# Set-up of a gated cross-attention on row halves of the matrix array, half of the input turned inside the attention loop

**Profiler page.** The page is one execution under the profiler, slowest core; times in us unless marked ns, Lnnn a source line. Parts: engine busy times, 40 slices in busy tenths (PEclk is TensorE's granted clock), DMA queues, the critical chain, the costliest instruction groups (busy, mean ns, idle before and its releaser), DMA issues.

```text
span 347.0 us, 9327 instructions
## 1 busy us (share of the span) xinstructions
PE 320.5 (92%) x2915; PEld 257.2 (74%) x2915; DVE 259.5 (75%) x725; ACT 217.2 (63%) x851; POOL 155.7 (45%) x139
## 2 busy tenths in 40 slices
PE   3999999899999999999999759999999999999990
PEld 3898766677778888887887548777778888878850
DVE  2699753788989999988986628899995755757451
ACT  1368478998888999999951127868644444444420
POOL 8153021333544544444443202457874746556452
PEclk9999999899999999999999969999999999999997
DMA  5960150224232341514153454666434343433200
GB/s 180 362 234 1 31 213 0 81 77 135 65 121 71 113 127 58 160 40 153 31 184 126 136 132 145 191 223 186 152 108 159 128 161 115 153 115 127 83 12 0
DMA packets 26675, 42.40 MB, mean 122 GB/s; under 512 B 2985, under 2 KB 20997, under 8 KB 26501
## 3 DMA queue, kind: packets, MB, share of 16 engines
q1 hardware_dynamic: 20805, 34.69, 29.8%
q0 software_dynamic: 1872, 4.23, 3.5%
q10 hardware_dynamic: 3952, 2.89, 2.9%
HBM read 29.56 MB, written 6.34 MB: 103 GB/s over the span
## 4 chain that ended last, share of the span: by engine, by line
PE 69%; ACT 9%; DVE 9%; DMA 3%; issue 3%; ACTq 2%; POOL 2%; SPq 1%; DVEq 0%; POOLq 0%
PE ps L968 19%; PE ps L983 17%; PE ps L834 11%; PE ps L865 10%; ACT WALL L680 6%; PE ps L825 4%; DMA WALL<-in_x_dram 3%; PE ps L804 2%; PE ps L816 2%; DVE bst L1057 2%; ACT WALL L403 2%; PE ps L935 1%; ACTq L710 1%; ACT pth L664 1%; DVE WALL L1031 1%
## 5 line engine op out<-in xcount | busy, mean ns | idle before, releaser
L680 ACT ACTIVATE WALL<-ps,nb 128x77 f32<-128x77 f32 x256 | 78.9, 361 | 13.7 <-DVE nb L1169 13.7
L968 PE MATMUL ps<-fxh,WALL 128*128 128x128 f16 x528 | 82.2, 224 | 3.1 <-DVE fxl L1303 3.0
L734 ACT ACTIVATE hid<-ps,b1c 128x128 f32<-128x128 f32 x184 | 52.2, 372 | 48.4 <-PE ps L968 48.4
L600 POOL TENSOR_TENSOR hl<-hid,hh 128x1024 f16<-128x1024 f32 x22 | 46.7, 2124 | 60.7 <-DVE hh L1324 60.7
L983 PE MATMUL ps<-WALL,hh 128*128 x184 | 69.1, 380 | 0.8 <-DVE yo L1294 0.8
L583 POOL TENSOR_TENSOR WALL<-WALL,rz 128x1232 f32<-128x1232 f32 x16 | 36.0, 2248 | 68.2 <-DVE rz L1200 68.2
L680 ACT ACTIVATION_READ_ACCUMULATOR WALL<-ps,nb 128x1 f32 x256 | 62.1, 243 | 0.0
L968 PEld LDWEIGHTS ps<-fxh,WALL 128*128 x528 | 49.7, 100 | 12.6 <-issue 5.7
L983 PE MATMUL ps<-WALL,hl 128*128 x184 | 49.9, 273 | 0.0
L865 PE MATMUL ps<-WALL,xth 128*128 128x462 f16 (+1 forms) x192 | 48.5, 336 | 0.4 <-ACT WALL L680 0.4
L834 PE MATMUL ps<-vwh,pth 128*128 128x256 f16 x160 | 44.1, 276 | 0.0
(11 more groups left out here) (147 smaller groups left out, 677.7 us busy)
## 6 DMA issues: line engine op xcount, KB each, us to landing
stage<-in_L_ffn_w_dram SPq DMA_DIRECT2D x16, 1024.0 KB, 5.5
w1c<-WALL SPq DMA_DIRECT2D x13, 512.0 KB, 3.0
rr<-rowbuf SPq DMA_DIRECT2D x23, 130.0 KB, 2.1
WALL<-in_x_dram SPq DMA_DIRECT2D x4, 512.0 KB, 10.8
xr<-in_x_dram ACTq DMA_DIRECT2D x16, 128.0 KB, 2.1
WALL<-in_L_xattn_Wq_dram SPq DMA_DIRECT2D x1, 1024.0 KB, 9.7
WALL<-in_L_xattn_Wv_dram SPq DMA_DIRECT2D x1, 1024.0 KB, 10.8
WALL<-in_L_xattn_Wo_dram SPq DMA_DIRECT2D x1, 1024.0 KB, 12.4
```

Source lines behind the costliest of these rows:

```text
L600: pool.tensor_tensor(hl[:, par, :, :], hid[:, par, :, :], hh[:, par, :, :], ALU.subtract).then_inc(f_hl, 1)
L680: ins = act.activation(probs[:, par, h * KEYS:(h + 1) * KEYS], S[g][:, (h - h0) * KEYS:(h - h0 + 1) * KEYS], ACT.Exp, bias=nb[:, h:h + 1], ...
L734: ins = act.activation(hid[:, par, cc, :], ps[2 + 2 * par + g][:, c * P:(c + 1) * P], ACT.Gelu, bias=b1c[:, bass.ds(e * FC + cc, 1)], scal ...
L968: ins = pe.matmul(dst, w, r[:, par, k, :], start=(k == 0 and i == 0), stop=(k == DK - 1 and i == 2))
```

**Starting point.**

| what | value |
|---|---|
| time, median of 3 runs | 348.74 us |
| the profiled execution's own time | 348.69 us |
| its span in the profile | 347.0 us |
| granted TensorE clock, mean | 0.979 |
| PE busy | 320.5 us (92%) |
| DVE busy | 259.5 us (75%) |
| ACT busy | 217.2 us (63%) |
| POOL busy | 155.7 us (45%) |
| chain that ended last, by engine | PE 69%, ACT 9%, DVE 9%, DMA 3% |

**Computes.**

```python
xn = layernorm(x)                                   # x: (2, 1024, 256)
Q, K, V = heads(xn @ Wq), heads(ctx @ Wk), heads(ctx @ Wv)   # ctx: (2, 77, 256), 16 heads of 64
probs = softmax(Q @ K.T / sqrt(64)) * indicators    # (2, 16, 1024, 77)
x = x + tanh(g_attn) * (merge(probs @ V) @ Wo)
h = layernorm(x)
e = argmax(h @ wr + br)                             # one of 8 experts a row
x = x + tanh(g_ffn) * (gelu(h @ w1[e] + b1[e]) @ w2[e] + b2[e])
```

**Modification.**

`a` and VW are made per head, not per pair: the even head of a pair with rows 0 to 63 of the array, the odd one with rows 64 to 127, the two in turn and into different banks. The block-diagonal copy of K goes (`kbd`, 2464 elements a partition zeroed, becomes `kT`), and the columns of the probabilities are laid out with the 8 even heads first, each half padded to 640. ScalarE moves `k` and two of three `v` banks; V is scaled through a scaled copy of the context (`ctxV`). Only 8 of the 16 tiles of x are normalised and turned in the set-up. The other 8 are normalised by GpSimd at the head of steps 0 to 7 and turned in steps 1 to 8, in the free half of the third bank of the turned probabilities; their moments are taken in steps 0 and 1. The division is two GpSimd instructions with a signal each. TensorE runs 9 and then 2 matmuls of 512 columns on a dummy tile at the start, and the second half of x is loaded last. VW is six fills of b = 0, and four in step 0 and two in step 1 of b = 1. The core of the diff:

```diff
-    PK = 2 * KEYS
-    spans = [[(a, c * P - a * PK) for a in range(PAIRS) if -P < c * P - a * PK < PK] for c in range(KC)]
+    spans = [[(a, c % KCH * P - a * KEYS) for a in range(PAIRS) if -P < c % KCH * P - a * KEYS < KEYS]
+             for c in range(KC)]
+    VWC = [(j * KCH + c, min(2, KCH - c)) for c in range(0, KCH, 2) for j in range(2)]
...
-        NBD = PAIRS * B * 2 * KEYS
-        bd_all = early(0, NBD)
...
+        NKT = PAIRS * B * KEYS
+        kT = early(0, NKT).rearrange("p (a b k) -> p a b k", a=PAIRS, b=B)
+        wqT = early(0, PAIRS * D, NKT).rearrange("p (a d) -> p a d", a=PAIRS)
+        vb1 = early(1, PAIRS * WID)
...
+        ctxV = xr[:, :, :].rearrange("p r d -> p (r d)")[:, 0:DK * B * KEYS].rearrange("p (k m) -> p k m", k=DK)
+        warm = xt2[:, :, :].rearrange("p k m -> p (k m)").bitcast(F16)
...
-        VWF = KC // 2
-        VW_STEPS = {0: range(0, 3), 1: range(3, VWF)}
...
+        X0 = T // 2
+        GROUPS = [(0, X0), (X0, X0 + T // 4), (X0 + T // 4, T)]
+        BY_POOL = X0 // 2
         fills = [("ctxT", 0, "D")]
-        fills += [("k", g, "D") for g in range(NB)]
+        fills += [("k", g, "A") for g in range(NB)]
         fills += [("wqT", g, "A") for g in range(4)]
         fills += [("b1", 0, "A")]
-        fills += [("a", (b, k, g), "D") for b in range(B) for k in range(DK) for g in range(NB)]
-        fills += [("v", g, "D") for g in range(NB)]
-        fills += [("x", g, "D") for g in range(T // 2)]
-        fills += [("vw", (b, i), "D") for b in range(B - 1) for i in range(KC // 2)]
+        fills += [("a", (k, g, j), "D") for k in range(DK) for g in range(NB) for j in range(2)]
+        fills += [("v", g, "AD"[g % 2]) for g in range(NB)]
+        fills += [("vw", (0, i), "D") for i in range(2)]
+        fills += [("x", g, "D") for g in range(X0 // 2)]
+        fills += [("vw", (0, i), "D") for i in range(2, VWF)]
...
+        def a_place(n, of):
+            k, g, j = fills[n][1]
+            hs = heads_of(g)
+            return of[:, :, k, (j * PAIRS + hs.start) * KEYS:(j * PAIRS + hs.stop) * KEYS]
...
+        def v_parts(n):
+            g = fills[n][1]
+            pairs = heads_of(g).stop - heads_of(g).start
+            of = ps[n % 8][:, 0:pairs * B * KEYS].rearrange("p (a b k) -> p a b k", b=B, k=KEYS)
+            return [(vb[b][:, heads_of(g), OFF:OFF + KEYS], of[:, :, b, :]) for b in range(B)]
...
+            load_x(0)
             sp.dma_start(wv_s, wv.rearrange("(k p) n -> p k n", p=P)).then_inc(ld_wv, 16)
             sp.dma_start(wo_s, wo.rearrange("(a p) d -> p a d", p=P)).then_inc(ld_wo, 16)
+            load_x(1)
...
             def power(n):
-                h = slice((n - 1) * T // 2, n * T // 2)
+                h = slice(*GROUPS[n - 1])
...
+                for n, (t0, t1) in enumerate(GROUPS):
+                    if s == max(t0 - X0 - 2, 0) and n > 0:
+                        power(n + 1)
+                    if X0 + s == t0:
+                        pool.wait_ge(ln1_nr, n + 1)
+                if X0 + s < T:
+                    normal_x(X0 + s)
                 if has(s, 0):
                     pool.wait_ge(s_rz, s + 1)
-                    pv = probs[:, par, 0:HK].rearrange("p (h k) -> p h k", h=H)
-                    pool.tensor_tensor(pv, pv, rz[:, par, :].unsqueeze(2).to_broadcast([P, H, KEYS]),
-                                       ALU.mult).then_inc(s_nm, 1)
+                    for j in range(2):
+                        pv = probs[:, par, j * HALF:j * HALF + PAIRS * KEYS].rearrange("p (h k) -> p h k", h=PAIRS)
+                        pool.tensor_tensor(pv, pv, rz[:, par, j * PAIRS:(j + 1) * PAIRS].unsqueeze(2).to_broadcast(
...
-                if kind == "wqT":
+                if kind == "k":
+                    act.wait_ge(filled, n + 1)
+                    act.activation(kT[:, heads_of(arg), :, :].rearrange("p a b k -> p (a b k)"),
+                                   bank[:, 0:(heads_of(arg).stop - heads_of(arg).start) * B * KEYS],
+                                   ACT.Copy).then_inc(act_out, 1)
+                elif kind == "v" and who == "A":
+                    if arg == 0:
+                        act.wait_ge(vb_zero, 2)
+                    act.wait_ge(filled, n + 1)
+                    for to, of in v_parts(n):
+                        ins = act.activation(to, of, ACT.Copy)
+                    ins.then_inc(act_out, 1)
...
-                    act.wait_ge(ln1_nr, 2)
-                    for t in range(T // 2, T):
+                    act.wait_ge(ln1_nr, 1)
+                    for t in range(BY_POOL, X0):
                         act.activation(xn[:, t, :], xall[:, t, :], ACT.Identity, bias=nmr1[:, t:t + 1],
                                        scale=rstd1[:, t:t + 1]).then_inc(ln1_xn, 1)
...
+                    if g == NB - 1 and X0 + t < T:
+                        ins = act.activation(x_place(t, xth), x_bank(), ACT.Copy)
+                    ins.then_inc(s_ph, 1)
...
+            def vw_pair(b, i, banks, done):
+                c0, chunks = VWC[i]
+                for c in range(chunks):
+                    span = spans[c0 + c]
+                    for m, (a, o) in enumerate(span):
+                        for j in range(2):
+                            rows = slice(j * HD, (j + 1) * HD)
+                            ins = pe.matmul(banks[j][:, c * D:(c + 1) * D], vb[b][rows, a, OFF + o:OFF + o + P],
+                                            wo_s[rows, a, :], start=(m == 0), stop=(m == len(span) - 1))
+                            if c == chunks - 1 and m == len(span) - 1:
+                                ins.then_inc(done, 1)
+            def early_warm(count):
+                for _ in range(count):
+                    pe.matmul(ps[7][:, :], warm[:, 0:P], warm[:, :], start=True, stop=True)
+            pe.wait_ge(warmed, 1)
+            early_warm(9)
             pe.wait_ge(consts, NCONSTS)
...
+                    ins.then_inc(filled, 1)
+                    early_warm(2)
+                    continue
...
+                    if arg == 0 and kind == "k":
                         emptied(pe, of_kind["ctxT"][0])
-                        pe.wait_ge(ld_wk[0] if kind == "k" else ld_wv, 16)
+                        pe.wait_ge(ld_wk[0], 16)
+                    elif arg == 0:
+                        pe.wait_ge(ctxv_ok, 1)
+                        pe.wait_ge(ld_wv, 16)
...
                 elif kind == "a":
-                    b, k, g = arg
+                    k, g, j = arg
                     if n == of_kind["a"][0]:
                         all_emptied(pe, "wqT")
                         all_emptied(pe, "k")
-                    for i, a in enumerate(range(g * PPB, min((g + 1) * PPB, PAIRS))):
-                        ins = pe.matmul(bank[:, i * 2 * KEYS:(i + 1) * 2 * KEYS], wqT[:, a, k * P:(k + 1) * P],
-                                        kbd[:, a, b, :, :].rearrange("p j k -> p (j k)"), start=True, stop=True)
+                    if j == 0:
+                        continue
+                    hs = heads_of(g)
+                    for a in range(hs.start, hs.stop):
+                        for h in range(2):
+                            rows = slice(h * HD, (h + 1) * HD)
+                            ins = pe.matmul(a_bank(n - 1 + h)[:, :, (a - hs.start) * KEYS:(a - hs.start + 1) * KEYS],
+                                            wqT[rows, a, k * P:(k + 1) * P], kT[rows, a, :, :], start=True, stop=True)
+                            if h == 0 and a == hs.stop - 1:
+                                ins.then_inc(filled, 1)
                 elif kind == "x":
-                    first = 2 * arg < T // 2
-                    pe.wait_ge(ln1_xf if first else ln1_xn, 2 * arg + 2 - (0 if first else T // 2))
+                    first = 2 * arg < BY_POOL
+                    pe.wait_ge(ln1_xf if first else ln1_xn, 2 * arg + 2 - (0 if first else BY_POOL))
                     for k in range(DK):
                         for i in range(2):
                             ins = pe.transpose(bank[:, (k * 2 + i) * P:(k * 2 + i + 1) * P],
                                                xn[:, 2 * arg + i, k * P:(k + 1) * P], ident[:, :])
                 elif kind == "vw":
-                    b, a = arg
+                    b, i = arg
                     if n == of_kind["vw"][0]:
                         all_emptied(pe, "v")
                         pe.wait_ge(ld_wo, 16)
-                    for j in range(2):
-                        chunk = spans[2 * a + j]
-                        for i, (pair, o) in enumerate(chunk):
-                            ins = pe.matmul(bank[:, j * D:(j + 1) * D], vb[b][:, pair, OFF + o:OFF + o + P],
-                                            wo_s[:, pair, :], start=(i == 0), stop=(i == len(chunk) - 1))
+                    if i % 2 == 0:
+                        continue
+                    vw_pair(b, i - 1, (ps[(n - 1) % 8], bank), filled)
+                    continue
...
```

(191 more changed lines are left out.)

17 lines of the change are left out of this document (8 added, 9 removed).

**Predicted.** It took the set-up to hold everything back, paced by VectorE after the change; 6 us (set-up) plus 2 us (steps 0 and 1) minus 2.3 us (x in the steps) gave 5.7 us off, 343.0 us, range 338.5 to 347.0.

**Effect.** Slower: a run takes 1.3% more time than it did.

The changed kernel takes 352.31 us (median of 4 runs, 352.19 to 355.86) against 348.62 us before: a ratio of 1.0127, 95% interval 1.0101 to 1.0153 (the ratios here are taken from the single runs and differ a little from those of the medians). It is 3.7 us slower.

What follows compares the result with a forecast made beforehand.

Steps and rivals of the forecast that it cites:

- the set-up: Before the first scores: shorter work on a, VW and x brings them from 40.83 to about 35 us, 6 us saved.
- x in the steps: Eight attention steps: two more transpositions each, 0.22 us a step, about 0.35 us where ACT and DVE bind; 2.3 us added.
- the second term: Steps 0 and 1: second sequence's vw shrinks about 2 us, turning of probabilities starts after half a division; together 2 us saved.
- The row halves overlap: Set-up: the halves run side by side, a needs about 4.3 us of TensorE, VW's 48 instructions about 5.4 us.
- The strongest way to end slower: Row halves do not overlap: a keeps 8.6 us, each VW costs 10.8 us, time about 353 us; chance of slower 0.09.
- VectorE would set its pace: Set-up: TensorE alone would finish 9 us earlier, but VectorE's evacuations of a, moments, v, x and vw limit it.
- The warm-up: Start of the set-up: the k fills, 0.22 us an instruction before, may gain from it; no size given.

**Why the prediction was wrong.**

The prediction said 343.0 us: 6 us from the set-up, 2 us from steps 0 and 1, and 2.3 us paid for x in the steps. The time rose by 3.7 us. The failed step is the second term, "of the two I count 2 us": it took the VW of the second sequence in steps 0 and 1 as work that gets shorter, and put the wait for the banks at nothing. Of the 9.4 us between forecast and outcome, 6.3 us belong to this term, 2.0 us to the set-up and 1.1 us to x.

**The main cause of the loss is a new wait in step 0, and beside it, nearly as large, the half of x that was moved into the steps.** The set-up became 4.0 us shorter, and the stretch from the first scores to the last product with VW 7.66 us longer: 3.74 us for the wait, 3.36 us for x (2.3 us of it forecast), 0.56 us left over. The forecast had no term for the wait. VW of the second sequence is now made in pairs, one bank for each row half, and the second pair waits until both banks of the first are emptied. ScalarE copies the second bank only after its second group of exponentials. TensorE idled 3.7 us (42.52 to 46.19), did the second pair at half clock (4.17 us, not 2.41), and the first division started at 52.35 us, 15.5 us after the first scores; before it was 9.1 us. With the second pair in two other banks and no such wait, the stretch from the first scores to the last product fell from 150.73 to 146.99 us and the median from 352.31 to 350.81 us. With only the order of these pieces (four in step 0, the third waiting for both banks, three low parts ahead of the reciprocal) put into the kernel before, that kernel rose from 348.7 to 351.24 us, and the same stretch by 3.86 us in its profiled execution. How the loss is shared between the idle time and the lower clock behind it was not measured apart.

Point by point, in the profiled executions, from the kernel before to the changed one:

- The row halves overlap, as forecast. `a` took 4.94 us (forecast 4.3, before 8.61), VW of one sequence 5.7 us (forecast 5.4, before 7.6). The strongest way to end slower, that they do not overlap, was not what happened.
- The set-up gave 4.0 us, not 6. That VectorE would set its pace was right: TensorE waited 2.45 us before VW, until VectorE had done the moments of x and the last low parts of `a` and then copied V. TensorE finished VW at 34.9 us, where the forecast had the first scores; but the last two fills lie in banks 0 and 1, which the scores write, and their emptying took another 1.92 us. With these fills moved to other banks the wait went, and the time did not fall (352.82 us), in an execution that lost 2.3 us earlier in the set-up, in part to a lower clock.
- Steps 0 and 1 should have given 2 us. With the wait taken away and the second half of x left out, the stretch from the first scores to the last product still took 143.63 us against 143.07 before: no gain. ScalarE gets the first VW piece only when the whole pair is done (2.41 us of TensorE, where one piece took 1.31), a third copy and low part stand before the division, and the split of the division let four transpositions start but not the other six (54.80 us, released by the second half).
- x in the steps was put at 2.3 us, by two transpositions at 0.22 us and 0.35 us where ScalarE and VectorE bind. It costs 3.4 us with the wait gone and 3.8 us beside it (the same stretch with and without the second half of x). Between the first and the ninth division it cost 2.65 us, near the forecast. What the forecast put at nothing is 0.45 us before the first division (0.9 us beside the wait), where a shift and a tile's normalisation stand ahead of it. The mechanism was right and the size too small.
- The sum: 4.0 us off in the set-up and 7.66 us on behind it make the last product 3.65 us later, and the span 3.6 us longer.

The warm-up brought little: k took 0.15 us an instruction, not 0.22, but its second part waited for its weights until 8.99 us, and the next product started at 12.12 us, when Wq had landed, against 12.94.

The Trainium skill, "TensorEngine Tiling (Array Packing)", section "Gotcha 1: PSUM Pressure", says that different row tiles write to different banks and that this raises the pressure on PSUM; under "PSUM Bottleneck" it warns that the copy out of PSUM may become the limit after a fourfold speed-up of TensorE. This trace agrees as far as it goes, at a speed-up under two: all three new waits of TensorE (2.45, 1.92 and 3.7 us) end with a VectorE instruction that empties a bank. The halves are not needed for such a wait: the kernel before, with its pieces paired, idled 2.01 us for the same reason.

**What to carry to other kernels.**

When two outputs are made side by side, in two banks, both banks are taken and released together: look at who empties the second one, and at what it does first. Before counting a saving on an engine that feeds a chain, write down the order in which the next engines serve it, and look in the trace whether the clock is lower after idle time there. A ring of banks ends wherever the number of fills says; count which banks the last fills hold.

**What the runs showed of the hardware.**

- Two products of 64 rows in the two halves of the array ran side by side: 64 instructions in 4.94 us where 64 with 128 rows took 8.61, 1.74 times as fast, both at a granted clock of 1.00. The Trainium skill, "TensorEngine Tiling (Array Packing)", section "Theoretical Speedup", gives up to 2 times.
- Idle stretches of TensorE were followed by work at 1.2 GHz in some executions and not in others. After 3.7 us in step 0 the clock fell in all four kernels that had this stretch. After 2.45 us in the set-up it fell in three profiled executions (VW's 20 instructions took 3.68, 4.12 and 3.42 us) and stayed at 2.4 GHz in three others (2.43 us), in set-ups with the same instructions. It fell after 2.01 us in the kernel before with its pieces paired, and not after 1.97 us in the changed kernel with the second pair in other banks. Before the ten transpositions of step 2 TensorE idles 1.65 us in the kernel before and in its paired variant: the first ran them at the lower clock (2.00 us), the second did not (1.31 us).

```profile
62.16 2.00 PE L825 MATMUL ps<-ident,WALL 128*128 128x128 f32 x10 [1.65 <-POOL WALL L583]
...
64.00:66.00 2.00, 2.00 (x11) 1.45 (x10) 2.00 (x1) 2.00 (x15) 0.00 (x0) 0.50 0.00 0
```

- A fall of the clock cost nothing in one place and something in another. The fall in the kernel before cost nothing: from its second to its fifth division it took 25.22 us, and its variant without that fall 25.23 us. A fall near 84 us in the changed kernel with the reciprocal moved forward cost 1.4 us.
- The Trainium skill, "TensorE: Matmul & The Clock Gate", section "What's actually happening", says of the start of a kernel that how many products run at the lower clock varies from run to run. The traces here show such variation in the middle of one. In the four runs of the changed kernel with the second pair in other banks the time goes with the mean granted clock (349.78 us at 0.985, 351.89 us at 0.969); in the runs of the kernel before it does not (347.92 us at 0.979, 349.42 us at 0.985). How much of the spread of the medians comes from the clock is therefore open.
